# Slot memory cleared during the first attention, expert bias added by VectorE, slots laid in 4 KB pieces, and all scatters ahead of the gathers

## The edit

The zeros of the slot memory are written from a tile that GpSimd sets in attention 0, by SyncE behind the loads of x, and no longer in attention 1. The bias is no longer a matmul: the eight bias rows are loaded to all partitions, and VectorE adds the expert's row while it moves the result out of PSUM, in place of ScalarE's copy; VectorE therefore loads the experts' numbers of a group into registers as TensorE does. In slot and result memory the four slots of a chunk are interleaved, so that a partition's piece is 4 KB; five integer instructions a group turn slot positions into such row numbers. Results are stored four slots at a time from two buffers, and not two at a time from three. There are six reload buffers in place of four; the reloads follow a step formula, GpSimd makes all scatters ahead of the first gather, and the combining of tiles starts at slot step 51 in place of 31, one tile every 7/3 slots.

```diff
+LC = 4
+ROWS = [-(-n // LC) * LC * P for n in SLOTS]
...
+                sp.wait_ge(s_xin[B - 1], 16)
+                sp.wait_ge(s_zr, 1)
+                for xd in c["xd"]:
+                    n = xd.shape[0] // P
+                    sp.dma_start(xd.rearrange("(i p) d -> p i d", p=P), zero[:].unsqueeze(1).broadcast_to([P, n, D])
+                                 ).then_inc(c["s_zero"], 16)
                 pr.store_context(sp)
                 pr.store_masks(sp)
...
+    def load_bias(self, sp):
+        sp.dma_start(self.bias[:], self.w["L1_ffn_b"].rearrange("e n -> (e n)").partition_broadcast(P)
+                     ).then_inc(self.s_b, 16)
...
-    NX, NR = 2, 4
+    NX, NR = 2, 6
...
-    def clear_slots(self, act):
-        act.wait_ge(self.s_zero, 1)
-        for g in range(NG):
-            act.dma_start(self.xd[g].rearrange("(i p) d -> p i d", p=P),
-                          self.zero[:].unsqueeze(1).broadcast_to([P, SLOTS[g], D])).then_inc(self.s_zero, 16)
...
-            dve.tensor_copy(self.slot[:, :, cols], self.sl[:, :, 0:n]).then_inc(self.s_slot, 1)
+            si, ra, rb = (v[:, :, 0:n] for v in (self.si, self.ra, self.rb))
+            link(dve, dve.tensor_copy(si, self.sl[:, :, 0:n]))
+            link(dve, dve.tensor_scalar(ra, si, P - 1, 2, ALU.bitwise_and, ALU.logical_shift_left))
+            link(dve, dve.tensor_scalar(rb, si, 7, LC - 1, ALU.logical_shift_right, ALU.bitwise_and))
+            link(dve, dve.tensor_tensor(ra, ra, rb, ALU.bitwise_or))
+            link(dve, dve.tensor_scalar(si, si, 9, 9, ALU.logical_shift_right, ALU.logical_shift_left))
+            dve.tensor_tensor(self.slot[:, :, cols], si, ra, ALU.bitwise_or).then_inc(self.s_slot, 1)
...
-    UNITS = [(g, k, min(2, SLOTS[g] - k)) for g in range(NG) for k in range(0, SLOTS[g], 2)]
+    UNITS = CHUNKS
...
-    for g, step in ((0, 31), (1, 59), (2, 81)):
-        for j in range(GROUPS[g]):
-            COMBINE[step + 2 * j] = START[g] + j
     tail = max(rt.SEND[n] for n in rt.SEND if n <= STEP0) + 1
-    AGAIN = {2 * j: (tail + j,) for j in range(START[3] - tail)}
-    AGAIN[24] = AGAIN.get(24, ()) + tuple(range(START[3], START[3] + 4))
-    AGAIN[50] = tuple(range(START[3] + 4, NT))
+    AGAIN = {}
+    for t in range(tail, NT):
+        AGAIN.setdefault(max(0, (t - tail - 5) * 5 // 2 + 4 if t > tail + 5 else 0), []).append(t)
+    COMBINE = {(NT - tail) * 23 // 10 + 10 + 7 * t // 3: t for t in range(NT)}
...
                 sp.dma_start(xin[n % NXIN][:, 0:size, :],
-                             rt.xd[g][k * P:(k + size) * P, :].rearrange("(i p) d -> p i d", p=P)
+                             rt.xd[g][k * P:(k + LC) * P, :].rearrange("(p j) d -> p j d", j=LC)[:, 0:size, :]
                              ).then_inc(s_xin[n % NXIN], 16)
...
-                sp.dma_start(yd[g][k * P:(k + size) * P, :].rearrange("(i p) d -> p i d", p=P),
-                             ys[u % NY][:, 0:size, :]).then_inc(s_stored[u % NY], 16)
+                sp.dma_start(yd[g][k * P:(k + LC) * P, :].rearrange("(p j) d -> p j d", j=LC),
+                             ys[u % NY][:]).then_inc(s_stored[u % NY], 16)
...
-                pe.matmul(o_, rt.ones[0:32, :], mw.be[:, e], start=True, stop=False)
                 n = 0
                 for x_, w_ in ((xh, mw.wh), (xl, mw.wh), (xh, mw.wl)):
                     for k in range(KT):
-                        last = pe.matmul(o_, x_[i % NH][:, k, :], w_[:, k, e], start=False, stop=(n == 3 * KT - 1))
+                        last = pe.matmul(o_, x_[i % NH][:, k, :], w_[:, k, e], start=(n == 0), stop=(n == 3 * KT - 1))
                         n += 1
...
-                act.copy(ys[u % NY][:, j, :], Y[i % len(Y)]).then_inc(s_y, 1)
...
+            def result(i):
+                g, (u, j) = SLOT_GROUP[i], UNIT_OF[i]
+                if i == 0:
+                    dve.wait_ge(mw.s_b, 32)
+                if i == FIRST_SLOT[g]:
+                    dve.wait_ge(rt.s_slot, 2 * g + 2)
+                    where[g] = chosen(mybir.EngineType.DVE, g)
+                dve.wait_ge(s_E, i + 1)
+                if j == 0 and u >= NY:
+                    dve.wait_ge(s_stored[u % NY], 16 * (u // NY))
+                dve.tensor_tensor(ys[u % NY][:, j, :], Y[i % len(Y)], mw.bias[:, bass.ds(where[g][i - FIRST_SLOT[g]], D)],
+                                  ALU.add).then_inc(s_y, 1)
...
-            for t in range(tail + 2, START[3]):
-                rt.send(pool, t)
-            for t in range(START[1]):
-                fetch(t)
-            for t in range(START[3], NT):
+            for t in range(tail + 2, NT):
                 rt.send(pool, t)
-            for t in range(START[1], NT):
+            for t in range(NT):
                 fetch(t)
```

More of the change, by code:

```diff
@@ L175, in _program @@
     s_vw, s_go = stack.enter_context(nc.semaphore("vw")), stack.enter_context(nc.semaphore("gout"))
+    s_zero = stack.enter_context(nc.semaphore("zero"))
+    xd = [nc.dram_tensor(f"slot_scratch{g}", (ROWS[g], D), F32, kind="Internal").ap() for g in range(NG)]
     s_sent = [stack.enter_context(nc.semaphore(f"sent{i}")) for i in range(Routing.NR)]
@@ L187, in _program @@
     first = attention0(nc, sem, sbuf, xt, col, dict(
-        x=x, xs=xs, ident=ident, mhalf=mhalf, pr=pr, ffnw=ffnw, w=w, hmean=hmean, hrstd=hrstd, hamax=hamax))
+        x=x, xs=xs, ident=ident, mhalf=mhalf, pr=pr, ffnw=ffnw, w=w, hmean=hmean, hrstd=hrstd, hamax=hamax, xd=xd,
+        s_zero=s_zero))
     att0.close()
@@ L195, in _program @@
     mw = MoeWeights(nc, sem, fold, w, ident)
-    rt = Routing(nc, sem, mw, xt, fold, dict(w, ident=ident, mhalf=mhalf), s_sent)
+    rt = Routing(nc, sem, mw, xt, fold, dict(w, ident=ident, mhalf=mhalf), s_sent, s_zero, xd)
     att = attention1(nc, sem, down, xt, dict(ident=ident, mhalf=mhalf, nneg=nneg, s_vw=s_vw, s_go=s_go, vscr=vscr,
@@ L848, in attention0 @@
         yve = sbuf(st, "a0_yve", [P, 2])
+        zero = sbuf(st, "a0_zero", [P, D])
+        s_zr = s("zr")
         with nc.Block() as block:
@@ L1069, in _ @@
                 pr.selectors(pool)
+                pool.memset(zero[:], 0.0).then_inc(s_zr, 1)
                 for t in range(FIRST, LAST + 1):
@@ L1636, in __init__ @@
         assert KT * EW * 4 <= 2 * fold.size
+        self.tail_at = fold.base + KT * EW * 4
         self.rows_at = -(-(fold.base + 2 * fold.size + KT * EW * 4) // 32) * 32
-        self.be = nc.alloc_sbuf_tensor_at("m_be", [32, EW], F32R, offset=self.rows_at)
+        self.bias = nc.alloc_sbuf_tensor_at("m_bias", [P, EW], F32, offset=self.rows_at)
         at = fold.end
@@ L1643, in __init__ @@
         self.rg = nc.alloc_sbuf_tensor_at("m_rg", [NE, D], F32, offset=at)
[L1644 to L1647, removed]
+        self.bg = nc.alloc_sbuf_tensor_at("m_bg", [P, NE], F32, offset=at + D * 4)
+        self.end = at + D * 4 + NE * 4
         self.base, self.EW, self.w, self.ident = fold.base, EW, w, ident
@@ L1650, in __init__ @@
         self.s_c, self.s_T, self.s_h, self.s_l = sem("mw_c"), sem("mw_T"), sem("mw_h"), sem("mw_l")
-        self.s_bhl, self.s_b = sem("mw_bhl"), sem("mw_b")
+        self.s_b = self.s_in[2]
     def load_experts(self, sp):
@@ L1662, in load_rows @@
         sp.dma_start(self.rg[:], w["L1_ffn_Wg"]).then_inc(self.s_in[2], 16)
-        sp.dma_start(self.braw[:], w["L1_ffn_b"]).then_inc(self.s_c, 16)
         sp.dma_start(self.bg[:], w["L1_ffn_bg"].partition_broadcast(P)).then_inc(self.s_c, 16)
@@ L1705, with __init__ @@
 class Routing:
-    NX, NR = 2, 4
-    def __init__(self, nc, sem, mw, xt, fold, c, s_sent):
-        self.mw, self.xt, self.c, self.s_sent = mw, xt, c, s_sent
+    NX, NR = 2, 6
+    def __init__(self, nc, sem, mw, xt, fold, c, s_sent, s_zero, xd):
+        self.mw, self.xt, self.c, self.s_sent, self.s_zero, self.xd = mw, xt, c, s_sent, s_zero, xd
         self.at, self.limit, self.nc = -(-mw.end // 32) * 32, fold.base, nc
@@ L1721, in __init__ @@
         self.xn = [place(f"r_xn{i}", [P, D]) for i in range(self.NX)]
-        self.xr = [place(f"r_xr{i}", [P, D]) for i in range(self.NR)]
+        self.xr = [nc.alloc_sbuf_tensor_at(f"r_xr{i}", [P, D], F32, offset=fold.limit - (i + 1) * D * 4)
+                   for i in range(self.NR)]
         self.xT = [place(f"r_xT{i}", [P, KT, P]) for i in range(2)]
@@ L1732, in __init__ @@
         self.lt = place("r_lt", [P, NE, NE])
-        self.zero = place("r_zero", [P, D])
         self.lg, self.ls, self.ex, self.tk, self.l2 = (place("r_" + v, [P, n, NE]) for v in ("lg", "ls", "ex", "tk", "l2"))
@@ L1743, in __init__ @@
         self.sl = place("r_sl", [P, 2, n])
+        self.si, self.ra, self.rb = (place("r_" + v, [P, 2, n], I32) for v in ("si", "ra", "rb"))
         self.past = place("r_past", [1, max(SLOTS), NE])
         self.who = place("r_who", [1, max(SLOTS)])
-        self.slot = place("r_slot", [P, 2, NT], U32)
+        self.slot = place("r_slot", [P, 2, NT], I32)
         self.gate = place("r_gate", [P, 2, NT])
@@ L1752, in s @@
```

(62 more changed lines are left out.)

## What the kernel has to compute

```python
def _L1_ffn_ref(x, W, b, Wg, bg):
    K = 2
    gate_logits = (jnp.einsum('bsd,ed->bse', x, Wg) + bg) / TEMP
    gate_scores = jax.nn.softmax(gate_logits, axis=-1)
    topk_scores, topk_idx = jax.lax.top_k(gate_scores, K)
    expert_outputs = jnp.einsum('bsd,eod->bseo', x, W) + b
    selected = jnp.take_along_axis(expert_outputs, topk_idx[..., None], axis=2)
    output = jnp.sum(selected * topk_scores[..., None], axis=2)
    return output
...
x = x + _L0_xattn_ref(_layernorm(x, axis=-1), ctx_768, ...)
x = x + _L0_ffn_ref(_layernorm(x, axis=-1), ...)
x = x + _L1_xattn_ref(_layernorm(x, axis=-1), ctx_768, ...)
x = x + _L1_ffn_ref(_layernorm(x, axis=-1), L1_ffn_W, L1_ffn_b, L1_ffn_Wg, L1_ffn_bg)
```

## Where the time went without the edit

| what | value |
|---|---|
| time, median of 3 | 1168.19 us |
| profiled execution, its time and its span | 1174.37 us, 1172.4 us |
| granted TensorE clock, mean of the span | 0.912 |
| TensorE busy | 1032.8 us, 88% |
| VectorE busy | 860.0 us, 73% |
| ScalarE busy | 732.9 us, 63% |
| GpSimd busy | 532.7 us, 45% |
| first product of a slot on the chain of waits | at 966.93 us |
| last group of products on that chain | at 1144.41 us, 0.92 us long |
| 1050 to 1100 us: TensorE, VectorE, GpSimd busy | 46.17, 19.09, 27.84 us |
| the same stretch: granted clock, busy share of the DMA engines | 0.86, 0.78 |
| waits of over 2 us named "issue" on the chain among the slots | 2.32 at 964.61, 5.50 at 1025.04, 2.85 at 1073.21, 2.67 at 1115.43 us |

### One profiled run, no edit

How to read it: one execution, slowest core, us unless ns; L and a number is a source line. 1 busy time by engine, 2 the same in 40 slices (tenths; PEclk the granted TensorE clock), 3 DMA queues, 4 the chain that set the end, 5 groups by cost and what they waited for, 6 DMA issues and landing times. The chain is left out here.

```text
span 1172.4 us, 21331 instructions
## 1 busy us (share of the span) xinstructions
PE 1032.8 (88%) x6570; PEld 878.1 (75%) x6570; DVE 860.0 (73%) x2133; ACT 732.9 (63%) x2328; POOL 532.7 (45%) x594
## 2 busy tenths in 40 slices
PE   7999999997998987886999399998999989988982
PEld 6777878876886664446999289998988977766761
DVE  6899998885775999976676368888899874333433
ACT  2676777761566996778777278886787642333430
POOL 2344554440002886430014246664677574464553
PEclk9999999995999997988999789998999995888986
DMA  8000000001224874994013762011211035787864
GB/s 274 2 1 1 2 1 1 2 2 44 109 107 153 284 271 180 343 340 151 1 51 118 262 196 65 31 44 55 77 55 54 21 126 157 222 247 259 260 209 143
DMA packets 101961, 144.25 MB, mean 123 GB/s; under 512 B 8903, under 2 KB 83487, under 8 KB 101855
## 3 DMA queue, kind: packets, MB, share of 16 engines
q1 hardware_dynamic: 82495, 113.29, 29.1%
q0 software_dynamic: 6144, 16.79, 4.5%
q10 hardware_dynamic: 13216, 12.85, 3.4%
HBM read 70.28 MB, written 72.60 MB: 122 GB/s over the span
## 5 line engine op out<-in xcount | busy, mean ns | idle before, releaser
L1396 ACT ACTIVATE a_U<-a_ps,a_mx 128x78 f32<-128x78 f32 x512 | 160.3, 375 | 15.1 <-DVE a_mx L1531 9.9
L1396 ACT ACTIVATION_READ_ACCUMULATOR a_U<-a_ps,a_mx 128x1 f32 x512 | 130.2, 255 | 0.0
L2945 ACT COPY m_ys<-m_ps 128x256 f32<-128x256 f32 x92 | 34.3, 373 | 123.2 <-PE m_ps L2916 122.4
L2962 DVE TENSOR_TENSOR m_xl<-m_ps,m_xh 128x256 fp32r<-128x256 f32 x92 | 39.0, 424 | 92.4 <-ACT m_xh L2938 91.6
L1469 POOL TENSOR_TENSOR a_xrs<-a_xve,mhalf 128x1 f32<-128x1 f32 x32 | 22.8, 713 | 180.6 <-DVE a_xve L1602 180.6
L1386 ACT CAST a_PT<-a_ps 128x512 fp32r<-128x512 f32 (+1 forms) x96 | 46.4, 518 | 74.0 <-PE a_ps L1317 48.4
L1298 PE MATMUL a_ps<-k_high,a_xnT 128*128 128x320 f32 x256 | 67.8, 346 | 25.3 <-ACT a_U L1396 24.8
L1916 POOL DMA_INDIRECT slot_scratch<-r_xr,r_slot x64 | 63.8, 996 | 54.0 <-issue 52.8
L1476 POOL TENSOR_TENSOR a_U<-a_U,a_rc 128x1280 f32<-128x1280 f32 x32 | 74.8, 2336 | 27.5 <-DVE a_rc L1521 27.2
L1531 DVE TENSOR_REDUCE a_mx<-a_ps 128x4 f32<-128x320 f32 x128 | 61.9, 483 | 30.8 <-PE a_ps L1298 29.9
L2998 POOL DMA_INDIRECT m_back<-back_scratch,r_slot x64 | 60.9, 951 | 47.2 <-DMA back_scratch<-m_ys 21.9
(11 more groups left out here) (298 smaller groups left out, 3387.1 us busy)
## 6 DMA issues: line engine op xcount, KB each, us to landing
up_scratch<-f_ub SPq DMA_DIRECT2D x24, 512.0 KB, 3.1
f_ul<-up_scratch SPq DMA_DIRECT2D x24, 512.0 KB, 6.0
back_scratch<-m_ys SPq DMA_DIRECT2D x44, 256.0 KB, 3.7
m_xin<-slot_scratch SPq DMA_DIRECT2D x20, 512.0 KB, 5.1
slot_scratch<-r_zero ACTq DMA_DIRECT2D x2, 2944.0 KB, 17.3
key_scratch<-p_keys SPq DMA_DIRECT2D x8, 640.0 KB, 6.9
k_raw<-key_scratch SPq DMA_DIRECT2D x8, 640.0 KB, 5.4
k_raw<-vw_scratch SPq DMA_DIRECT2D x4, 1280.0 KB, 7.6
```

The source lines that it names most:

```text
L1396: last = act.activation(U[a.p][:, h * KP:h * KP + NKEY + 1], bank(a, g)[:, (h % 4) * KP:(h % 4) * KP + NKEY + 1], ACT.Exp, bias=mx[a.p][:, ...
```

## Measured

Run time went down by 3.8%.

The kernel after took 1122.26 us (median of 4 runs, 1119.27 to 1124.51), the kernel before 1166.72 us (4 runs, 1159.88 to 1170.96). The ratio is 0.9623, with a 95% interval of 0.9569 to 0.9676: about 44 us faster, where 19 us had been forecast. The two profiled executions lie further apart, 1172.4 and 1119.7 us of span. Executions of the kernel before differ by up to 21 us, and the median of it that stands beside an experiment is of its fast runs: 1165.5 us (11 of 19) for the first four kernels tried and 1168.4 us (7 of 7) for the last two.

The account below looks back on a forecast made before the run. TensorE was taken to bound the expert stage, followed by a 27 us tail. The terms summed as 1168 - 23 + 3 + 1 + 1 = 1150 us, taken as 1149 us, range 1126 to 1174 us.

Parts of the forecast that it names:

- It was off the path before, so I count nothing: Clearing of slot memory, moved to attention 0 where the DMA engines stand idle: counted as no gain.
- I count 0.2 us a slot at the full clock and 0.4 us at the low one: Expert stage, bias matmul removed from TensorE: 11 us over about 57 full-clock slots, 12 us over some 30 low-clock ones.
- VectorE takes back some 3 us: Expert stage from step 51: VectorE's additions and combines need 1.26 us a slot against TensorE's 1.2 to 1.24 us.
- run beside TensorE's: Expert stage: VectorE's register loads were said to run beside TensorE's, with no time counted for them.
- Two terms of 1 us in the forecast: Integer instructions cost about 1 us more; 1149 taken instead of 1150 us because ScalarE and attention 1 are relieved a little.
- Larger pieces relieve the DMA engines (78% busy), which did not set the slots' pace; nothing again.: Expert stage's DMA traffic: larger pieces relieve the engines, but no gain in time was counted.
- The path to a slower kernel that was named: Expert stage: VectorE's waits keep the clock low, 57 slots take 1.95 us each, ending at 1185 us; chance of slower 0.12.
- keeps its twelve gathers behind the last store: Tail after the expert products: twelve gathers stay; two more combines and a larger last store cost 1 us.

Follow-up runs that it names:

- the first four kernels tried: Kernel before with clearing issued by SyncE (1151.5 us) or without bias matmul (1137.8 us); kernel after with 32-row (1154.6 us) or 128-row matmul added (1125.3 us).
- the last two: Kernel before with clearing in attention 0 and no bias matmul, 1112.5 us; kernel after with VectorE adding a fixed bias row, without register loads, 1118.2 us.

## Afterwards

### Why the prediction was wrong

It had the sign, but forecast 19 us where 44 us came. Two steps failed and two smaller ones missed on the other side.

**"It was off the path before, so I count nothing"**, said of the clearing. This was the wrong step, and it was worth more than the whole forecast. In the kernel before, ScalarE issued four DMAs of about 3 MB of zeros in attention 1, and its instruction stream stood still for 23.7 us (651.3 to 675.1 us); TensorE waited 22.8 us for it, and from 660 to 670 us no engine did anything. With SyncE issuing the same DMAs in the same stage this hole was gone and the kernel fell from 1165.5 to 1151.5 us, with the DMA engines as full as before. It did not give the whole 22.8 us: stores of rows came late behind the zeros on SyncE, and a smaller hole opened. Moved to attention 0, the zeros show no cost: the first product of the expert stage starts 24.9 us earlier in the kernel after. The prediction asked whether the transfers were on the path and not what their issuing engine does meanwhile. The page of the profile showed it: in its 23rd slice (645 to 674 us) TensorE's row stands at 3 tenths between nines while the DMA engines move 262 GB/s, and the line of clearing DMAs names ScalarE's queue.

**"I count 0.2 us a slot at the full clock and 0.4 us at the low one" for the bias matmul.** It was right that the matmul lay on the path, and the term was less than half in size. The step took the 0.31 us from the matmul's start to the next product's, and kept a part of it as a gap that would stay. The matmul cost 0.51 us at the full clock (1.44 to 0.93 us a slot) and 0.81 us at the low one (2.51 to 1.70 us), since its neighbours stopped overlapping: its weight load of 32 rows began 0.31 us behind the start of the 128-row transposes, where a load of 128 rows begins 0.11 us behind it, and the next load of 128 rows came another 0.31 us later, together with its product. What isolates this is a matmul of zeros put back into the kernel after (1122.3 us): with 32 rows it took 1154.6 us, with 128 rows 1125.3 us, for the same 256 columns. And with nothing but the bias matmul left out, the kernel before fell from 1165.5 to 1137.8 us. The Trainium skill, "TensorE: Matmul & The Clock Gate", section "LDWEIGHTS (loading the stationary operand)", says that a weight load of 32 rows takes as long as one of 128; the trace agrees (0.18 us for the bias rows in the kernel before, 0.19 us for the 128 rows of zeros). The same page, section "Step-by-step: what each phase is for", says that a weight load is pulled ahead of running matmuls "when (a) the row groups don't conflict, or (b) the LDWEIGHTS targets the background weight buffer". Between loads of 128 rows the trace agrees, with a load that starts at 1007.65 us among transposes of 0.38 us from 1007.54 us on; between 32 and 128 rows no load was pulled ahead in the slots shown here. Why is not shown.

**"VectorE takes back some 3 us", and its register loads "run beside TensorE's".** The first came near in size and not in its working: with a combine (the gated addition of a tile) every 7/3 slots a slot takes about 1.03 us of the chain in the last group (1071.92 to 1083.29 us, 11 slots), where 1.26 us was reckoned. That is 0.1 us over a slot without combining, some 4 us over 41 slots by estimate. VectorE's instructions of 0.42 us follow one another at 0.33 us; by these distances it needs 1.05 us a slot, again an estimate (0.33 + 0.33 + 3/7 of 0.92, from starts at 1085.13, 1085.46, 1085.79, 1086.30 and 1086.71 us). The second, with the heads of groups at nothing, missed. TensorE's waits at the heads of the slot groups, where it loads the experts' numbers, grew by 10.2 us in sum (11.0 to 21.2 us). With VectorE's loads taken away 7.4 us of that stayed (8.04, 6.14 and 4.29 us), so these loads explain little of it. With VectorE's loads in place and the 32-row matmul put back they were 6.02, 3.32 and 3.29 us, 8.6 us less: most of the growth comes with the faster slots. With only the bias matmul left out of the kernel before they were 6.5, 4.1 and 4.0 us. Why faster slots lengthen them is open. Two terms of 1 us in the forecast, for the integer instructions and for relief of ScalarE and attention 1, were separated by no run.

**"Larger pieces relieve the DMA engines (78% busy), which did not set the slots' pace; nothing again."** No gain from them is seen: the stretch of the products is no shorter with the whole change (145.6 us) than with the bias matmul alone left out (145.0 us). No run changed the pieces alone. The path to a slower kernel that was named, VectorE's waits holding the clock at its low level, did not come: the mean granted clock rose from 0.912 to 0.927.

**A tail that "keeps its twelve gathers behind the last store" and costs 1 us more.** The tail, from the last product to the end, costs 8.1 us more. Combining a tile frees a gather buffer, and combining now starts 20 steps later: 20 gathers in place of 12 start behind the last product, at 1.25 us each. GpSimd waited 18.1 us for combines, 9.1 us before; no run changed the start of combining alone. The sum by the traces is 24.9 us and 35.9 us less and 8.1 us more, 52.7 us of span between the two profiled executions; the medians differ by 44 us, since the profiled execution of before, at 1174.4 us, was slower than the four runs behind its median (1159.9 to 1171.0 us).

The main cause is therefore double: the clearing taken from ScalarE (24.9 us by the traces, give or take some 4; 14 us in runs with only the issuing engine changed) and the 32-row matmul taken from among 128-row ones (35.9 us of the products' stretch, 28 us in runs with nothing else changed). A kernel with only these two parts took 1112.5 us, no more than the whole change at 1122.3 us: larger pieces, six buffers and the order of scatters and gathers were not needed for the gain.

### What to carry to other kernels

An engine that issues a large DMA may stand still while it does: ScalarE stood 23.7 us at three DMAs of about 3 MB, and SyncE 27.3 us at four. Whether the bytes or the number of 1 KB pieces set that time was not tested. Look at the DMA queue rows of a computing engine beside that engine's own rows, give transfers of megabytes to SyncE, and put them where nothing urgent stands behind them in its stream. Price a small matmul by the distance between like instructions with and without it, not by its columns: among matmuls of 128 rows a single one of 32 rows cost 0.50 us a slot and one of 128 rows 0.12 us, so a bias of a few rows may be cheaper padded to 128 rows, or added where the result is moved. When a consumer's steps free the producer's buffers, starting the consumer later can move the producer's work behind the end, as it seems to have done here with eight gathers.

### What was not expected of the hardware

- Three DMAs of about 3 MB held ScalarE's instruction stream for 23.7 us, while the DMA engines moved 346 GB/s.
- A matmul of 256 columns cost 0.12 us with 128 rows and 0.50 us with 32 rows, between transposes and products of 128 rows.
- Zeros written from SyncE's queue beside attention left TensorE busy while the DMA engines were full (20.00 of 20 us at 365 GB/s, 680 to 700 us); what hurt was the 27.3 us for which SyncE's own stream stood, with stores of rows behind it.
- VectorE's instructions are recorded at 0.41 to 0.42 us but can follow each other in 0.33 us (1085.13, 1085.46, 1085.79 us), so busy time overstates a full engine.
